# Gate logits turned on column groups, block 3's norm and gates moved ahead, output stores in pairs

## What was changed

The logits of a group are made in one go when all four of its blocks are there: the gate weights, padded to 32 columns, are the weights, the rows stream, and each block writes its own 32 partitions of one PSUM region. ScalarE copies that region out (`LT`) and TensorE turns it back, so that the rows lie on the partitions again. Block 3's reciprocal root goes from ScalarE to GpSimd. In step 7 its statistics come ahead of block 5's norm on VectorE, and the transposes, projections and evictions of block 4's output come earlier on TensorE and ScalarE. Behind step 7, VectorE makes the gates of group 0 ahead of the last two operations of block 6's norm. The eight stores become four of two blocks each. The gate weights get a place of their own in SBUF.

```diff
@@ SyncE
-            def store(b):
-                sp.wait_ge(x4, b // 2 + 1)
-                sp.dma_start(out[b], X[:, b, :]).then_inc(stored, 16)
+            def store(n):
+                sp.wait_ge(x4, n + 1)
+                sp.dma_start(out[2 * n:2 * n + 2].rearrange("b p d -> p b d"), X[:, 2 * n:2 * n + 2, :]).then_inc(stored, 16)
...
@@ GpSimd
             for b in (1, 2):
                 late_rstd(b)
                 finish(b + 1)
+                if b == 2:
+                    late_rstd(3)
                 o_round(b + 3)
...
@@ ScalarE
-            def m_rstd(b):
-                rstd(m_ln, 2 * (b + 1), b, b + 1, m_rs, 0)
...
+            def m_lt_(g):
+
+                act.wait_ge(m_gl, g + 1)
+                nc.scalar.copy(LT[:, :], PS[:, 6, DM:DM + P]).then_inc(m_lt, 1)
+
             def m_ge_(g):
-                act.wait_ge(m_gl, g + 1)
+                act.wait_ge(m_lo, g + 1)
...
@@ ScalarE, step 7 (s == NB - 1)
                 if s >= 1:
                     a_exp(s - 1, 0)
+                if s == NB - 1:
+                    o_ev_(s - 3)
...
                 if s >= 1:
                     a_last_subtract(s)
+                if s == NB - 1:
+                    o_y_(s - 3)
...
                 if s == NB - 1:
-                    m_rstd(NB - 5)
-                if s >= 3:
-                    o_y_(s - 3)
+                    m_zt_(s - 5)
                 if s >= 1:
                     o_pe_(s - 1)
-                if s >= 5:
+                if 5 <= s < NB - 1:
                     m_zt_(s - 5)
...
@@ ScalarE, behind step 7
             a_exp(NB - 1, 0)
+            m_zt_(NB - 5)
             a_exp(NB - 1, 1)
-            m_zt_(NB - 5)
+            m_lt_(0)
             a_exp(NB - 1, 2)
             o_ev_(NB - 3)
+            m_ge_(0)
             a_exp(NB - 1, 3)
-            m_ge_(0)
             o_q_(NB - 2)
             o_pe_(NB - 1)
             o_ev_(NB - 2)
...
                 if v == GE_AT:
+                    m_lt_(1)
                     m_ge_(1)
...
@@ VectorE, step 7
+                if s == NB - 1:
+                    m_stats(s - 4, 0)
+                    m_stats(s - 4, 1)
+                    moe = False
                 if ahead:
                     a_stats(s + 4, 0)
                 if norm:
...
@@ VectorE, behind step 7
             m_stats(NB - 4, 1)
+            for k in range(6):
+                m_gates(0, k)
             for k in range(3, 5):
                 o_norm(NB - 2, k)
-            for k in range(6):
-                m_gates(0, k)
             third_rows(0)
...
@@ TensorE
-            def m_logits(g, lo, hi):
+            def m_logits(g):
+
                 if g == 0:
                     pe.wait_ge(L["gate"], 16)
-                pe.wait_ge(m_zt, GT * g + hi)
-                for j in range(lo, hi):
-                    for k in range(NL):
-                        at = LOG + NE * j
-                        ins = M(PS[:, 6, at:at + NE], MZT[:, g, k, P * j:P * j + P], GW[:, k, :],
+                pe.wait_ge(m_zt, GT * g + GT)
+                for k in range(NL):
+                    for j in range(GT):
+                        ins = M(PS[VW * j:VW * j + VW, 6, DM:DM + P], GW[:, k, :], MZT[:, g, k, P * j:P * j + P],
                                 start=(k == 0), stop=(k == NL - 1))
-                if hi == GT:
-                    ins.then_inc(m_gl, 1)
+                ins.then_inc(m_gl, 1)
+
+            def m_logits_turn(g):
+
+                pe.wait_ge(m_lt, g + 1)
+                TR(PS[:, 6, LOG:LOG + P], LT[:, :], I).then_inc(m_lo, 1)
...
@@ TensorE, behind step 7
             a_turn(NB - 1, 0)
+            m_transpose(NB - 5)
             a_turn(NB - 1, 1)
             o_rows(NB - 2)
-            m_transpose(NB - 5)
+            m_logits(0)
             a_turn(NB - 1, 2)
             o_transpose(NB - 3)
+            m_logits_turn(0)
             a_turn(NB - 1, 3)
-            m_logits(0, 2, GT)
             o_project(NB - 3)
...
                 if v == GE_AT:
-                    m_logits(1, 3, GT)
+                    m_logits(1)
                 e_out(v - 1)
-                if v in (2, 3):
-                    m_logits(1, (0, 2)[v - 2], v)
+                if v == GE_AT:
+                    m_logits_turn(1)
```

More of the change, by code:

```diff
@@ L121, in build @@
         SM = sb("SM", [P, 512])
+        LT = sb("LT", [P, P])
+        GW = sb("GW", [P, NL, VW])
         I = CON[:, 0:P]
@@ L165, in build @@
         SW2 = t(DM)
-        GW = t(NL * NE).rearrange("p (k n) -> p k n", k=NL)
         HST = t(512)
@@ L324, in build @@
         m_rp = sem("m_rp")
+        m_lt, m_lo = sem("m_lt"), sem("m_lo")
         e_xa, e_xd = sem("e_xa"), sem("e_xd")
@@ L400, in build @@
         GE_AT = 4
-        LOG = 512 - GT * NE
+        LOG = 2 * DM - P
         TC = [0, 2, 4, 10, NH0]
@@ L410, in gates_done @@
             return MGT * (g + 1) - g
-        def roots(b):
-            return b if b < GT else b - 1
         def last_bank(n, w):
@@ L459, in _ @@
             sp.dma_start(WST[:, 0, :].rearrange("p (e n) -> p e n", e=NE), w2).then_inc(L["w2"], 16)
-            for name, dst, src in (("gate", GW, gate), ("sw1", SW1, sw1), ("sw3", SW3, sw3)):
+            for name, dst, src in (("gate", GW[:, :, :], gate), ("sw1", SW1, sw1), ("sw3", SW3, sw3)):
                 sp.dma_start(dst, src).then_inc(L[name], 16)
             sp.dma_start(SW2, sw2).then_inc(L["sw2"], 16)
-            def store(b):
-                sp.wait_ge(x4, b // 2 + 1)
-                sp.dma_start(out[b], X[:, b, :]).then_inc(stored, 16)
+            def store(n):
+                sp.wait_ge(x4, n + 1)
+                sp.dma_start(out[2 * n:2 * n + 2].rearrange("b p d -> p b d"), X[:, 2 * n:2 * n + 2, :]).then_inc(stored, 16)
             for u in range(NG * NE):
@@ L477, in _ @@
                              XB[:, u % XS].rearrange("p j d -> p (j d)"), transpose=True).then_inc(e_td[u % XS], 16)
-            for b in range(NB):
-                store(b)
-            sp.wait_ge(stored, 16 * NB)
+            for n in range(NB // 2):
+                store(n)
+            sp.wait_ge(stored, 8 * NB)
         @block.gpsimd
@@ L559, in late_rstd @@
                 nc.gpsimd.tensor_scalar(LNV[:, b:b + 1], MV[:, b, 1:2], EPS, None, ALU.add).then_inc(m_rp, 1)
-                pool.wait_ge(m_rp, 2 * roots(b) + 1)
+                pool.wait_ge(m_rp, 2 * b + 1)
                 nc.gpsimd.tensor_tensor(RS[:, b:b + 1], LNV[:, b:b + 1], HALFM[:, 0:1], ALU.pow).then_inc(m_rp, 1)
@@ L638, in _ @@
             expert_rows(2)
+            expert_rows(3)
             late_rstd(GT + 1)
-            expert_rows(3)
+            expert_rows(4)
             late_rstd(GT + 2)
-            expert_rows(4)
+            expert_rows(5)
             late_rstd(GT + 3)
-            for u in range(5, NG * NE):
+            for u in range(6, NG * NE):
                 expert_rows(u)
@@ L822, in m_zt_ @@
                                PS[:, 6, 0:DM].rearrange("p (k n) -> p k n", k=NL)).then_inc(m_zt, 1)
+            def m_lt_(g):
+                act.wait_ge(m_gl, g + 1)
+                nc.scalar.copy(LT[:, :], PS[:, 6, DM:DM + P]).then_inc(m_lt, 1)
             def m_ge_(g):
-                act.wait_ge(m_gl, g + 1)
+                act.wait_ge(m_lo, g + 1)
                 if g >= 1:
                     act.wait_ge(m_gt, gates_done(g - 1))
-                logits = PS[:, 6, LOG:LOG + GT * NE].rearrange("p (b n) -> p b n", b=GT)
+                logits = PS[:, 6, LOG:LOG + P].rearrange("p (b n) -> p b n", b=GT)[:, :, 0:NE]
                 if g == 0:
@@ L887, in _ @@
                     a_exp(s - 1, 3)
-                if s >= 3:
+                if 3 <= s < NB - 1:
                     o_ev_(s - 3)
@@ L1203, in m_rows @@
             def m_rows(b):
[L1204 to L1207, removed]
+                dve.wait_ge(m_rp, 2 * (b + 1))
                 V_.tensor_scalar(MX[:, b, :], X[:, b, :], MV[:, b, 0:1], RS[:, b:b + 1], ALU.subtract, ALU.mult
@@ L1797, in _ @@
                     o_rows(s - 2)
+                if s == NB - 1:
+                    o_transpose(s - 3)
                 if s + 2 < NB:
@@ L1807, in _ @@
                     a_turn(s - 1, 2)
+                if s == NB - 1:
+                    o_project(s - 3)
+                if s >= 1:
                     a_turn(s - 1, 3)
@@ L1810, in _ @@
                     a_scores(s + 1)
-                if s == NB - 1:
-                    m_logits(0, 0, 2)
-                if s >= 3:
+                if 3 <= s < NB - 1:
                     o_transpose(s - 3)
@@ L1817, in _ @@
                     a_values(s - 1, 2)
-                if s >= 3:
+                if 3 <= s < NB - 1:
                     o_project(s - 3)
+                if s == NB - 1:
+                    m_transpose(s - 5)
                 if s >= 1:
@@ L1887, in _ @@
             a_turn(NB - 1, 0)
+            m_transpose(NB - 5)
             a_turn(NB - 1, 1)
             o_rows(NB - 2)
-            m_transpose(NB - 5)
```

(11 more changed lines are left out.)

## The computation

```python
x = x + tanh(g_xattn[0]) * L0_xattn(ctx, ctx, layernorm(x))
x = x + tanh(g_ffn[0])   * L0_ffn(layernorm(x))
x = x + tanh(g_xattn[1]) * L1_xattn(layernorm(x), ctx)   # 16 heads, int8 fake quantization of o
x = x + tanh(g_ffn[1])   * L1_ffn(layernorm(x))

def L1_ffn(x):                                   # 8 experts, the best 2 of a row
    scores = sigmoid(x @ gate.T)
    _, sel = top_k(scores + expert_bias, 2)
    out = (silu(x @ sw1.T) * (x @ sw3.T)) @ sw2.T            # shared expert, fp32
    for e in range(8):                                       # bf16
        xb = bf16(x * scores[:, e])                          # rows that chose e
        out += (silu(xb @ w1[e].T) * (xb @ w3[e].T)) @ w2[e].T
    return out
```

## Baseline

| what | value |
|---|---|
| time, median of 3 runs | 187.08 us (186.92 to 187.10) |
| profiled execution: its own time, its span | 186.96 us, 185.0 us |
| busy in the span: PE, DVE, ACT, POOL | 169.5, 151.6, 111.2, 102.7 us |
| PE busy in 140 to 150, 150 to 160, 160 to 170 us | 9.51, 9.75, 10.00 us |
| granted TensorE clock, mean | 0.997 |
| output stores | 8 of 128 KB, median 1.8 us to landing |

### One profiled run, no edit

One profiled execution on the slowest core, in us unless ns is written; L12 is line 12 of the kernel. 1 busy time (PEld: TensorE's weight loads), 2 busy tenths in 40 slices (PEclk: granted clock), 3 DMA queues, 4 the chain that ended last, 5 costly groups with the idle time before them and its releaser, 6 DMA issues.

```text
span 185.0 us, 3756 instructions
## 1 busy us (share of the span) xinstructions
PE 169.5 (92%) x1208; PEld 115.7 (63%) x1208; DVE 151.6 (82%) x455; ACT 111.2 (60%) x281; POOL 102.7 (55%) x177
## 2 busy tenths in 40 slices
PE   7989999998999999989768889889899899999991
PEld 7967666668565565555456666676578557656560
DVE  0799989985589989989998899999984897785663
ACT  2465044733432445764588999997799797574440
POOL 1079999996799431510295247565333569297000
PEclk9999999999999999999999999999999999999998
DMA  5979987100000000000000000000000079949943
GB/s 164 325 231 355 378 336 261 56 0 4 0 2 0 0 2 0 0 4 0 0 0 4 2 4 0 2 4 0 4 0 4 2 149 138 169 88 177 168 142 113
DMA packets 22771, 15.19 MB, mean 82 GB/s; under 512 B 17664, under 2 KB 21344, under 8 KB 22368
## 3 DMA queue, kind: packets, MB, share of 16 engines
q1 hardware_dynamic: 22112, 13.94, 29.6%
q10 hardware_dynamic: 640, 1.02, 1.5%
HBM read 9.68 MB, written 1.07 MB: 58 GB/s over the span
## 4 chain that ended last, share of the span: by engine, by line
PE 64%; ACT 15%; DVE 8%; DMA 5%; issue 4%; SPq 1%; DVEq 0%
PE PS L1843 9%; PE PS L1875 6%; PE PS L1473 5%; PE PS L1469 5%; PE PS L1470 5%; DMA CT<-ctxr 5%; ACT R L781 4%; ACT R L786 4%; PE PS L1574 4%; PE PS L1544 4%; PE PS L1671 4%; PE PS L1687 3%; PE PS L1508 3%; PE PS L1496 3%; PE PS L1657 2%
## 5 line engine op out<-in xcount | busy, mean ns | idle before, releaser
L1156 DVE TENSOR_REDUCE SM<-PS 128x8 f32<-128x1024 f32 x16 | 18.8, 1214 | 1.3 <-PE PS L1657 1.1
L357 POOL TENSOR_TENSOR R<-CT 128x512 f32<-128x512 f32 (+1 forms) x16 | 16.1, 1005 | 6.5 <-DMA CT<-ctxr 6.5
L573 POOL TENSOR_SCALAR R<-QT,SM 128x256 bf16<-128x256 f32 x32 | 15.9, 517 | 6.0 <-DVE SM L1235 5.7
L786 ACT ACTIVATE R<-PS 128x512 f32<-128x512 f32 x32 | 18.3, 604 | 0.8 <-PE PS L1671 0.7
L1671 PE MATMUL PS<-CON,R 128*128 128x128 f32 x128 | 18.3, 275 | 0.5 <-ACT R L786 0.5
L511 POOL TENSOR_TENSOR R<-R,ROW 128x256 f32<-128x256 f32 x8 | 5.8, 734 | 21.6 <-ACT R L723 10.9
L1357 DVE TENSOR_TENSOR R<-R,PS 128x512 bf16<-128x512 f32 (+1 forms) x17 | 11.6, 684 | 7.3 <-PE PS L1843 3.7
L582 POOL TENSOR_TENSOR R<-R 128x640 f32<-128x640 f32 (+1 forms) x12 | 15.0, 1282 | 2.8 <-DVE T_R L1081 2.8
L1671 PEld LDWEIGHTS PS<-CON,R 128*128 128x128 f32 x128 | 14.3, 140 | 2.1 <-issue 1.7
L920 ACT ACTIVATE R<-PS 128x512 f32<-128x512 f32 x17 | 10.1, 595 | 9.0 <-PE PS L1843 8.8
L1843 PE MATMUL PS<-R 128*128 128x512 bf16 x60 | 15.4, 379 | 0.0
(11 more groups left out here) (172 smaller groups left out, 452.4 us busy)
## 6 DMA issues: line engine op xcount, KB each, us to landing
WST<-w SPq DMA_DIRECT2D x3, 1024.0 KB, 11.8
T_R<-lagged SPq DMA_DIRECT2D x2, 768.0 KB, 8.2
X<-x SPq DMA_DIRECT2D x2, 512.0 KB, 4.8
CT<-ctxr SPq DMA_DIRECT2D x2, 512.0 KB, 8.1
y<-X SPq DMA_DIRECT2D x8, 128.0 KB, 1.8
WQP<-wqp ACTq DMA_DIRECT2D x1, 512.0 KB, 7.3
WKV<-wkv SPq DMA_DIRECT2D x1, 512.0 KB, 10.4
R<-sw SPq DMA_DIRECT2D x3, 128.0 KB, 3.4
```

The source lines that it names most:

```text
L357: return eng.tensor_tensor(KV[:, h % RING, lo:hi, 0:32].rearrange("p c (i j) -> p c i j", i=4), k[:, :, 0:4].unsqueeze(3).to_broadcast([P, ...
L573: nc.gpsimd.tensor_scalar(XB[:, u % XS, j, :], MX[:, b, :], GG[:, b, e:e + 1], 1.0, ALU.mult, ALU.mult).then_inc(e_xb, 1)
L786: nc.scalar.activation(ET[:, b % 2, 4 * k:4 * k + 4, :], PS[:, 4 + k % 2, :].rearrange("p (h n) -> p h n", h=4), ACT.Exp).then_inc(a_ex, 1)
L1156: V_.tensor_reduce(MX1[:, b % 2, 8 * c:8 * c + 8], S4[:, 8 * c:8 * c + 8, :], AX.X, ALU.max, negate=True).then_inc(a_mx, 1)
```

## Measured

Change in run time: +0.76%.

| what | before | with the change |
|---|---|---|
| time, median (8 runs each) | 186.78 us (186.67 to 187.10) | 188.19 us (187.36 to 189.06) |
| ratio to before, 95% interval | 1 | 1.0076 (1.0057 to 1.0095) |
| profiled execution: its own time, its span | 186.96 us, 185.0 us | 187.38 us, 185.6 us |
| mean granted clock of the profiled execution | 0.997 | 1.0 |

The kernel is slower by 1.41 us in the median. The eight executions fall into two groups, and the granted clock of TensorE goes with them: four take 187.36 to 187.52 us at a mean clock of 1.0, four take 188.85 to 189.06 us at 0.986 to 0.991. The profiled one is of the first group.

What follows compares the result with a forecast made beforehand. From about 146 us to the last matmul TensorE was taken to bound the kernel, with the last attention block's path before it. The sum +1.65 - 0.8 - 0.3 = +0.55 us gave 187.6 us, range 186.6 to 188.5.

Steps and rivals of the forecast that it cites:

- The size of the wait: Before the first shared hidden matmul: 2.2 us from the gates' end, so it starts near 147.6, an added 1.65 us.
- What came back: Two savings: 0.8 us from the second half's logits in the TensorE-bound stretch, about 0.3 us from the stores at the end.
- the turn: Second half's logits, TensorE-bound stretch: turning them back takes 0.12 us, beside about 0.57 for eight matmuls in column groups.
- The stores in pairs: At the kernel's end: one pair of blocks stored behind the last sum ends about 0.3 us sooner.
- The rival: Logits over a microsecond earlier, gates ending by 144.5, TensorE starting near 146.7: 186.7 us; faster by over 0.2% given 0.24.

## Afterwards

### Why the prediction was right in its direction, and what it left out

**The main cause.** VectorE makes the gates of group 0 ahead of the last two small operations of block 6's norm. ScalarE's rounding of block 6 waits for these, and its copy of block 7 stands behind the rounding, so TensorE has nothing to do for 1.74 us. With the norm alone put back ahead of the gates, the kernel took 185.93 us in place of 188.19, and became faster than before (186.68 beside it). With the gates alone moved ahead in the kernel before, it took 190.10 in place of that 186.68. The prediction named this wait, and it forecast slower, 187.6 us; 188.19 was measured, where the kernel before took 186.78. The same wait has a second price, that TensorE's clock falls in four of the eight executions, which is some 1.5 us in each of these.

**The size of the wait.** The forecast was that the first hidden matmul would start 1.65 us later; in the profiled execution it started 1.35 later, at 147.32. The gates came earlier than assumed: their exponential ended at 143.03, where 143.1 to 143.5 was put, and from the gates' end to the matmul it took 2.04 us and not 2.2. The rounding itself is late by 2.14 us (143.43 to 145.57), but the copy behind it, which waited for the attention's values before, only by 1.38 (144.61 to 145.99); this is what TensorE feels.

**What came back.** The logits and what else lies behind the first hidden matmul were to give 0.8 us, and up to the end of the last sum that stretch became 0.54 us shorter. The chain of waits has the logits of the second group at 0.57 us, as forecast, and the turn at 0.17 where 0.12 was put; between them the output matmuls of the unit take 0.54 in place of 0.44, which the sum did not count. That leaves 0.64 us. The last 0.1 us is not traced to one wait. It is not the price of the late start, as with the norm alone put back ahead of the gates, where the hidden matmul is not late, the stretch is also 0.54 us shorter than before (35.58 against 36.13).

The Trainium skill, in TensorEngine Tiling (Array Packing), section When to Use Tiling, advises for a narrow streamed operand to swap it with the stationary one and to tile by columns. The trace agrees: the second group's logits and their turn took 0.74 us in the chain of waits in place of 1.5 us for the eight-column form.

The stores in pairs were to give 0.3 us and gave 0.27: the last one is issued 0.7 us sooner after the last sum, but a pair lands 0.4 us later than a block.

These terms sum to +0.54 us by the trace and were +0.55 in the forecast. So close an agreement is luck: the delay was forecast 0.30 us too long, and what comes back 0.29 us too large. The executions at full clock, 187.36 to 187.52 us, lie within 0.3 us of the 187.6 that was predicted. Here too something cancels: the forecast counted from 187.08 us, the median of three runs, while eight runs of the kernel before have 186.78.

**The step that was left out.** The sum counted the wait as a delay only, with every matmul behind it at full clock. In four of the eight executions the mean granted clock was 0.986 to 0.991, and these took 188.85 to 189.06 us, 1.5 us more than the others; the median lies between the two groups. So the median grew by 1.41 us, where +0.55 was forecast, and the measured 188.19 would lie further from the forecast if that had not started 0.3 us too high. With seven unused matmuls in the gap, all five executions took 187.41 to 187.66 us at 0.996 or more. So the order of two small operations costs twice: some 1.5 us as a delay (187.4 against 185.9 with the norm ahead, both at full clock), and about as much again in the executions in which the clock falls. In the kernel before with the gates alone first, the trace shows the fall itself: 2.1 us without a matmul, then 0.50, which is 1.2 GHz, from about 146.6 to 150.0, through work that kept TensorE busy. With the whole change, a mean clock of 0.991 over a span of 187.2 us comes, as an estimate, to 3.4 us at 0.50, as much as that stretch.

The Trainium skill, in TensorE: Matmul & The Clock Gate, section Part 1: The HAM clock gate, has the clock as a gate that is set by how busy TensorE was of late, with two levels, half and full. The trace agrees on the levels, 0.50 and 1.00, and on what precedes the fall, a stretch in which TensorE had no work.

**What else was open.** The rival, that the logits come early enough for the gates to cost nothing, fell: they came 0.5 us earlier, and to pay for the new order with what came back they would have had to come over a microsecond earlier. With the norm alone put back ahead of the gates, the early gates bring next to nothing by themselves either: the first hidden matmul starts at 145.91 against 145.97, and what this kernel wins on the one before lies behind it, 0.54 us up to the last sum and 0.26 us from there to the end. The profiled execution of the whole change was one at full clock, so that in this kernel the clock falls at just this wait is concluded from the filled gap and not seen in a trace. And why a wait of 2.1 us brought the fall in all four executions of one kernel, and in three of six of another, stays open.

### What to carry to other kernels

When a block of work is moved ahead on one engine, look for the short operation that it now stands in front of, and follow who waits for it through the in-order queues of the other engines: here two operations of 0.14 and 0.16 us, held back by 2.2 us of gates, held up the rounding, the copy behind it and TensorE. Count a gap on TensorE like this one, of about 2 us, twice, once as a delay and once for the clock that may fall, and look at the spread of the executions with the clock of each before trusting a median. A change made of several parts is worth taking apart: with the norm left ahead of the gates the other parts together win 0.75 us, and with it behind them the whole loses 1.41.

### What the runs showed of the hardware

The granted clock can fall in a wait of about 2 us on TensorE that follows dense work at full clock, in some executions of the same kernel and not in others. By the mean clock it fell, with the whole change, in four of eight executions, with VectorE's next rows put ahead of the norm too in three of six, and with the gates alone moved ahead in four of four. The profiled executions of the first two kept full clock through waits of 1.74 and 2.13 us; that of the third fell 2.0 us into a wait of 2.10. A shorter wait, 1.27 to 1.37 us near 90 us, in a stretch less dense (TensorE busy for 15.8 to 15.9 of the 20 us from 80 to 100), brought no fall in any of the six profiled executions. Where the trace holds the fall, the clock stayed at half for about 3.4 us, and the four transposes at the start of that stretch took 1.11 us in place of 0.66. With matmuls put in the gap whose result nobody reads, the mean clock was 0.996 or more in five of five executions.
